# One graph-attention and transformer kernel: a one-hot block, a slab remainder and a pair of transposes moved

### What is the reference?

```python
def gat_layer(x, W, a_s, a_d, b, edge_index, concat):
    h = (x @ W).reshape(n, H, C)
    alpha_s = jnp.einsum('nhc,hc->nh', h, a_s)
    alpha_d = jnp.einsum('nhc,hc->nh', h, a_d)
    e = jax.nn.leaky_relu(alpha_s[src] + alpha_d[dst], NEG_SLOPE)
    m = jax.ops.segment_max(e, dst, num_segments=n)
    e = jnp.exp(e - m[dst])
    denom = jax.ops.segment_sum(e, dst, num_segments=n)
    alpha = e / (denom[dst] + EPS)
    out = jax.ops.segment_sum(h[src] * alpha[:, :, None], dst, num_segments=n)
...
    # graph part: elu between two gat_layers; then in each transformer layer
    scores = jnp.einsum('bqhd,bkhd->bhqk', q, k) + bias
    attn = jax.nn.softmax(scores, axis=-1)
    ctx = jnp.einsum('bhqk,bkhd->bqhd', attn, v).reshape(b, s, H * DK)
    h = h + ctx @ attn_o[i]
```

### What was edited?

The second one-hot block is made and counted before the first slab's first remainder. The remainder of slab 4 (head 2's first slab) is taken after head 0's weights are normalized instead of before its mask; on TensorE the last block of head 1's features is split around the transposes of those weights. In each transformer layer the fourth pair's transposes and their copies stand between value projections 2 and 3 instead of behind both.

```diff
 # ScalarE, each layer
                     value_copy(2)
+                    probT_copy(ly, 3)
                     value_copy(3)
-                    probT_copy(ly, 3)
                     probT_copy(ly, 4)
 # VectorE, start
+            one_hots(1)
             dve.wait_ge(first_hi_ready, 1)
...
             act_low(0, 1)
-            for n in range(1, 3):
-                one_hots(n)
+            one_hots(2)
             split(1, 1)
...
             graph_leaky(0)
-            split(4, 0)
             dve.wait_ge(count_ready, 2)
...
             graph_norm(0)
+            split(4, 0)
             alphas(1, 1, 0)
             split(5, 1)
 # TensorE, start
-            count_edges(0, 1)
+            count_edges(0, 2)
             pe.wait_ge(first_lo_ready, 1)
...
-            count_edges(1, 3)
+            count_edges(2, 3)
...
             count_edges(12, EC // 4)
-            features(1, 1, 2, groups=(2, 3))
+            features(1, 1, 2, groups=(2,))
+            pe.wait_ge(h_ready, 1 * 4 + 2)
+            by_tokens(3, 3, act_hi, act_lo, bank[5][:, 0:HALF], chunks=range(4))
             turn_weights(0)
+            by_tokens(3, 3, act_hi, act_lo, bank[5][:, 0:HALF], chunks=range(4, KC)).then_inc(slab_used, 1)
 # TensorE, each layer
                     value(2)
+                    turn_probs(ly, 3)
                     evicted(11)
                     value(3)
-                    turn_probs(ly, 3)
                     turn_probs(ly, 4)
```

### What did one profiled run look like?

One profiled execution on the slowest core, in us unless ns is written; L12 is line 12 of the kernel. 1 busy time (PEld: TensorE's weight loads), 2 busy tenths in 40 slices (PEclk: granted clock), 3 DMA queues, 4 the chain that ended last, 5 costly groups with the idle time before them and its releaser, 6 DMA issues.

```text
span 671.0 us, 11273 instructions
## 1 busy us (share of the span) xinstructions
PE 656.2 (98%) x4324; PEld 612.8 (91%) x4324; DVE 495.4 (74%) x1188; ACT 388.7 (58%) x702; POOL 20.3 (3%) x34
## 2 busy tenths in 40 slices
PE   8998999999999999999999999999999999999996
PEld 6998999999999999889888998889998889988896
DVE  6998859586777877878675787648696757876486
ACT  5335654647474747346674866557576647666471
POOL 3000000000000000020000000000000000000000
PEclk9999999999999999999999999999999999999999
DMA  8735445373726333345441244304553521533001
GB/s 333 297 118 189 148 181 207 127 263 117 271 85 251 141 119 142 142 171 212 151 169 70 75 158 143 141 19 142 212 212 122 200 74 45 188 142 142 19 1 47
DMA packets 15411, 100.34 MB, mean 150 GB/s; under 512 B 2517, under 2 KB 3201, under 8 KB 6273
## 3 DMA queue, kind: packets, MB, share of 16 engines
q1 hardware_dynamic: 12320, 89.18, 36.6%
q0 software_dynamic: 1936, 9.86, 3.8%
q10 hardware_dynamic: 1104, 0.61, 0.3%
HBM read 98.83 MB, written 0.81 MB: 148 GB/s over the span
## 4 chain that ended last, share of the span: by engine, by line
PE 76%; DVE 11%; ACT 7%; issue 4%; DMA 1%; POOL 0%; SPq 0%; DVEq 0%; POOLq 0%; ACTq 0%
PE bank L1327 15%; PE bank L1329 14%; PE bank L1328 14%; PE bank L1346 4%; PE bank L1451 4%; PE bank L1351 4%; PE bank L1348 4%; PE bank L1576 4%; PE bank L1603 4%; DVE w_lo L762 3%; PE bank L1589 3%; ACT w_hi L428 2%; PE bank L1385 1%; PE bank L1371 1%; DMA raw<-in_slabs 1%
## 5 line engine op out<-in xcount | busy, mean ns | idle before, releaser
L428 ACT ACTIVATE w_hi<-raw 128x2304 fp32r<-128x2304 f32 (+3 forms) x77 | 154.8, 2031 | 13.1 <-PE bank L1351 7.4
L762 DVE TENSOR_TENSOR w_lo<-raw,w_hi 128x2304 fp32r<-128x2304 f32 (+3 forms) x57 | 136.6, 2400 | 13.4 <-ACT w_hi L428 11.6
L1327 PE MATMUL bank<-w_hi,act_hi 128*128 128x384 f32 x306 | 105.1, 344 | 0.9 <-DVE act_lo L786 0.7
L1329 PE MATMUL bank<-w_hi,act_lo 128*128 128x384 f32 x306 | 102.4, 335 | 0.0
L1328 PE MATMUL bank<-w_lo,act_hi 128*128 128x384 f32 x306 | 102.3, 334 | 0.0
L1327 PE MATMUL bank<-act_hi,w_hi 128*128 128x256 f32 x336 | 97.8, 291 | 0.0
L1328 PE MATMUL bank<-act_lo,w_hi 128*128 128x256 f32 x336 | 94.9, 282 | 0.0
L1329 PE MATMUL bank<-act_hi,w_lo 128*128 128x256 f32 x336 | 94.8, 282 | 0.0
L1327 PEld LDWEIGHTS bank<-act_hi,w_hi 128*128 128x128 f32 x336 | 64.1, 191 | 2.9 <-issue 2.9
L633 ACT ACTIVATE prob<-prob,nmax 128x256 f32<-128x256 f32 x96 | 47.6, 497 | 30.9 <-DVE nmax L1083 30.9
L1328 PEld LDWEIGHTS bank<-act_lo,w_hi 128*128 128x128 f32 x336 | 64.2, 191 | 0.0
(11 more groups left out here) (199 smaller groups left out, 1202.2 us busy)
## 6 DMA issues: line engine op xcount, KB each, us to landing
raw<-in_slabs SPq DMA_DIRECT2D x71, 1152.0 KB, 5.2
av<-in_avec POOLq DMA_DIRECT2D x8, 768.0 KB, 4.4
bias<-dist_dram POOLq DMA_DIRECT2D x1, 2304.0 KB, 9.5
raw<-in_slabs SPq DMA_DIRECT2D x2, 672.0 KB, 3.9
raw<-in_slabs SPq DMA_DIRECT2D x2, 576.0 KB, 7.4
res<-in_x SPq DMA_DIRECT2D x2, 384.0 KB, 3.7
av<-in_a POOLq DMA_DIRECT2D x1, 768.0 KB, 4.4
out<-v_nat SPq DMA_DIRECT2D x4, 192.0 KB, 1.9
```

The lines of the kernel that those rows point to most:

```text
L428: nc.scalar.activation(w_hi[0:rows, r, 0:n], raw[0:rows, r, 0:n], ACT.Copy)\
L762: nc.vector.tensor_tensor(w_lo[0:rows, r, 0:n], raw[0:rows, r, 0:n], w_hi[0:rows, r, 0:n].bitcast(F32), ALU.subtract)\
L1327: nc.tensor.matmul(to, a_hi, b_hi, start=start, stop=False)
L1329: return nc.tensor.matmul(to, a_lo, b_hi, start=False, stop=stop)
```

### What were the times without the change?

| | |
|---|---|
| time, median of 3 runs | 671.86 us (671.73 to 672.35) |
| the profiled execution's own time, its span | 672.67 us, 671.0 us |
| TensorE (PE) busy | 656.2 us, 98% |
| VectorE (DVE) busy | 495.4 us, 74% |
| ScalarE (ACT) busy | 388.7 us, 58% |
| granted TensorE clock, mean | 0.998 |
| TensorE's wait for head 0's weights, first 75 us | 0.8 us |
| TensorE's wait for their transposed copy, first 75 us | 0.8 us |
| TensorE's waits from 75 to 245 us | none listed |

### Faster or slower?

New time over old: 0.9977, so close to no change.

The changed kernel took 671.24 us in the median (20 executions, 669.62 to 672.44), the kernel before 672.27 us in the same comparison (20 executions, 671.73 to 673.26). The ratio is 0.9977, with a 95% interval of 0.9971 to 0.9984: faster by 0.23%. This ratio is not that of the two medians (0.9985); it lies close to that of the means (670.73 and 672.23 us, 0.9978). One thing is needed to read these numbers: the changed kernel has two groups of times, nine executions at 669.62 to 669.93 us with a mean granted clock of 0.998, and eleven at 671.24 to 672.44 us with 0.995 to 0.997. The profiled execution belongs to the lower group.

A forecast was written before the change was run, and what follows sets the result against it. TensorE, 98% busy, was taken as the bound. Start 0.7 us less 0.3 us lost at slab 4 gives 0.4, plus 1.5 from the transposes is 1.9 us: 671.86 - 1.9 = 670.0 us, range 668.7 to 671.4.

The forecast's parts named there:

- the slab part: Slab 4: head 0's weights some 2.5 us sooner, but VectorE waits for count copies before head 0's ELU; about 0.3 us lost.
- the transposes: Transformer layers: with a value projection between, probability copies finish in time, saving all 1.5 us of four TensorE waits.
- The early one-hot block: Kernel start: its eight counting products fill TensorE's 0.72 us idle before the first product; some 0.7 us gained, and it carries.
- The idle time in front of that block: Before head 2's third block: TensorE arrives early and waits about 2 us for ScalarE's copy behind head 0's ELU.
- the strongest way to a slower end: New 2 us idle lowers TensorE's clock while transposes move their wait to context products: about 673.3 us; slower 0.06.

### Why was the prediction right or wrong?

The main cause of the gain is the move of the fourth pair's transposes between the two value projections. Alone it brought the kernel from 671.98 us, its time in a second comparison, to 669.68 us, 2.3 us. The main cause that the whole change ended at no more than 0.23% is the slab part, the later remainder of slab 4 with the split block of features on TensorE: alone it made the kernel slower by 0.17% (673.13 us), and without it the other two parts took 669.16 us.

- Predicted 670.0 us within 668.7 to 671.4, faster: the time of 671.24 us lies within, near the upper end, and the direction was right. The gain in the medians is 1.0 us instead of 1.9 us. That the time came so near is in part luck: two errors of opposite sign stand behind it, a gain of the transposes that was put too low and a fall of the clock that was left out, and the median depends on how the 20 executions split, nine near 669.8 us and eleven near 671.4 us.
- The transposes were to give 1.5 us, the sum of four listed waits. This term was mis-sized: 2.3 us. The mechanism was right, but a listed wait ends when the first transpose begins; in the first layer the eight transposes behind it then took 1.11 us instead of 0.87 us, 0.24 us more.
- The early one-hot block was to give 0.7 us. It gave about 0.5 us (669.68 us with the moved transposes alone, 669.16 us with the block as well; the two groups of times overlap). The idle time of 0.72 us in front of the first product belongs to the one profiled execution. The first product began 3.13 us after TensorE's first transposes there, but 2.16 us and 2.51 us after them in the traces of two other kernels without the early block, in which ScalarE began on the first slab earlier. With the early block it was 3.12 us in the kernel without the slab part. So the part moves 0.92 us of counting (half of the 1.83 us that two blocks took in the chain of before) into a gap that is not always there: an estimate from these rows puts the gain between nothing and 0.9 us, from execution to execution.
- The slab part was to lose 0.3 us, because head 2's third block waits for a copy behind head 0's ELU, and that ELU waits for VectorE. The step held and was a little dearer: VectorE stood 0.43 us for the count copies, the copy came 0.38 us later, and the kernel lost 0.48 us (669.16 us without the part; 669.64 us with it and with TensorE's new idle time filled by 20 matmuls that nobody reads). That the aggregation started 2.9 us earlier was worth nothing, as forecast.
- The idle time in front of that block was put at about 2 us, and measured 2.48 us. That it could lower the clock was named only as the strongest way to a slower end and left out of the sum. This is the step that failed: it happens in part of the executions. In the traced execution of the kernel with the slab part alone the clock was 0.53 for 3 us after the idle time, at a price of 1.58 us; of 20 executions of the whole change eleven lie in the group some 1.6 us above the other, and with the 20 matmuls in the gap all six lie in the lower group. The slower end of 673.3 us did not come, as the fall costs less than the transposes give, and their wait did not move on to the context products: no such wait is listed in the trace after.

The sum by what was measured: -2.3 us (transposes), -0.5 us (one-hot block), +0.5 us (slab chain) and, for the clock, 1.6 x 11/20 = +0.9 us give -1.4 us in the mean; the ratio of 0.9977 is -1.5 us of 672.27.

What stays open: why the clock falls in some executions and not in others, with the idle time about the same (2.47 us in the trace where it fell, 2.48 us in the one where it did not). No run here was made to show it. The end of the kernel shows the same scatter: in all six traces TensorE's last product ends 6.1 to 6.2 us before the end of the span, and in the last 2.5 us, where it has no work, the granted clock was 0.50 in three of them and 0.77 to 0.85 in the others. These last microseconds count in an execution's mean clock (0.998 in the trace of before, where it fell nowhere else), so a mean somewhat below 1 need not mean a fall within the work.

### What carries over to other kernels?

Before you hurry an engine, look for the next thing that it will wait for: the aggregation came 2.9 us sooner, and TensorE spent the gain waiting for a bank whose copy hung on another engine's chain, which the same change had made longer. On an engine that is the bottleneck, a small repeated wait can cost more than its idle time (here 0.38 us and another 0.24 us), so price it from the chain of waits, from the end of the last instruction to the end of the first group after it. Several short idle times joined into one longer one can cost more than their sum, since the clock may fall behind it (two of 0.8 us were closed here, and one of 2.48 us came); look at the spread of the times, not at one profile alone.

### What did the hardware show that was not expected?

An idle time of 2.47 us in a stream that is otherwise dense was enough for the granted clock to fall to 0.53 in one trace, and it stayed at 1.00 in another after 2.48 us. The kernel before had two waits of 0.8 us at the same stage, the second ending 1.4 us after the first, and its clock was 1.00 there. With twenty matmuls of zeros in the idle time (2.36 us) it was 1.00 in the trace, and none of six executions lay in the upper group of times.
